# Context attention of the second layer: scores multiplied once, in the turned form, and copied out by ScalarE

**Trace summary.** The page is one execution under the profiler, slowest core; times in us unless marked ns, Lnnn a source line. Parts: engine busy times, 40 slices in busy tenths (PEclk is TensorE's granted clock), DMA queues, the critical chain, the costliest instruction groups (busy, mean ns, idle before and its releaser), DMA issues. The chain is left out here.

```text
span 3930.3 us, 76548 instructions
## 1 busy us (share of the span) xinstructions
PE 3826.5 (97%) x31486; PEld 2846.4 (72%) x31486; DVE 2304.9 (59%) x4840; ACT 1210.3 (31%) x3125; POOL 1296.6 (33%) x1085
## 2 busy tenths in 40 slices
PE   8999999999999999999999999999999999999997
PEld 5777777777777777867756556677777777777785
DVE  4555555555555555545554414577777777776557
ACT  3223223222222322224433221222332332333444
POOL 2020202011010202002222022477787777783222
PEclk9999999999999999999999999999999999999999
DMA  4111122212111212110131473112112112101100
GB/s 151 65 56 64 65 65 65 65 54 76 44 65 48 82 44 76 55 71 23 40 117 48 149 265 124 57 35 57 55 43 57 56 41 58 51 20 31 37 2 22
DMA packets 159845, 254.98 MB, mean 65 GB/s; under 512 B 28112, under 2 KB 66640, under 8 KB 157712
## 3 DMA queue, kind: packets, MB, share of 16 engines
q1 hardware_dynamic: 121872, 188.15, 14.6%
q0 software_dynamic: 13104, 47.98, 3.5%
q10 hardware_dynamic: 24528, 13.96, 1.9%
HBM read 216.97 MB, written 33.10 MB: 64 GB/s over the span
## 5 line engine op out<-in xcount | busy, mean ns | idle before, releaser
L581 PE MATMUL swishmax_attended<-swishmax_weights_t,swishmax_context 128*128 128x128 f32 x4096 | 520.1, 275 | 3.4 <-DVE swishmax_values_t L505 3.4
L581 PEld LDWEIGHTS swishmax_attended<-swishmax_weights_t,swishmax_context 128*128 128x128 f32 x4096 | 487.9, 192 | 3.8 <-issue 3.8
L1632 ACT ACTIVATE context_weights_t<-context_weights_t 128x512 f32<-128x512 f32 x512 | 304.5, 628 | 590.9 <-DVE context_weights_t L1702 587.8
L595 PE MATMUL swishmax_bank<-ahead_stream,ahead_w 128*128 128x512 f32 x1024 | 463.9, 596 | 6.7 <-DMA ahead_stream<-in_context_t_dram 6.7
L1621 POOL TENSOR_TENSOR context_partial<-context_partial,context_weights_t 128x512 f32<-128x512 f32 x300 | 382.2, 1274 | 174.4 <-ACT context_weights_t L1632 154.4
L435 ACT ACTIVATE swishmax_xes<-swishmax_score,swishmax_neg_max 128x512 f32<-128x512 f32 x256 | 177.1, 694 | 807.0 <-DVE swishmax_neg_max L470 807.0
L409 POOL TENSOR_TENSOR swishmax_values_t<-swishmax_pair 128x256 f32<-128x256 f32 x32 | 23.3, 728 | 1170.3 <-ACT swishmax_pair L452 1170.1
L1687 DVE TENSOR_REDUCE context_neg_max<-context_score 128x1 f32<-128x512 f32 x512 | 317.7, 682 | 132.3 <-PE context_score L1788 132.1
L581 PE MATMUL swishmax_attended<-swishmax_weights_t,swishmax_sides 128*128 128x128 f32 x3072 | 384.9, 275 | 0.0
L581 PEld LDWEIGHTS swishmax_attended<-swishmax_weights_t,swishmax_sides 128*128 128x128 f32 x3072 | 363.6, 192 | 0.0
L1702 DVE TENSOR_TENSOR context_weights_t<-context_score,context_shift 128x512 f32<-128x512 f32 x512 | 317.3, 681 | 61.2 <-PE context_score L1803 34.4
(11 more groups left out here) (399 smaller groups left out, 6438.1 us busy)
## 6 DMA issues: line engine op xcount, KB each, us to landing
ahead_stream<-in_context_t_dram SPq DMA_DIRECT2D x78, 1024.0 KB, 5.7
swishmax_context<-in_context_dram POOLq DMA_DIRECT2D x32, 1024.0 KB, 5.9
swishmax_down<-_L_xattn_value_down_dram SPq DMA_DIRECT2D x64, 256.0 KB, 4.9
swishmax_up<-in_L_xattn_value_up_dram SPq DMA_DIRECT2D x32, 512.0 KB, 6.0
ahead_values<-ahead_staged SPq DMA_DIRECT2D x14, 1024.0 KB, 9.6
context_values<-ahead_values SPq DMA_DIRECT2D x56, 256.0 KB
experts_w<-in_L_ffn_W_dram SPq DMA_DIRECT2D x16, 512.0 KB
context_shift<-context_minima ACTq DMA_DIRECT2D x32, 256.0 KB, 4.5
```

The source lines that it names most:

```text
L581: last = nc.tensor.matmul(product(i)[:, m, :], side(left, c, k, m), weights_t[:, n % 2, right, k, :], start=c == 0 and k == 0 and m == 0 a ...
L595: last = nc.tensor.matmul(bank_t[:], w_key[:, k, g * P:(g + 1) * P], context_t[:, c, k, :], start=k == 0, stop=k == DC - 1)
L1632: nc.scalar.activation(weights_t[:, n % SLOTS, r], weights_t[:, n % SLOTS, r], ACT.Exp).then_inc(exped, 1)
```

**Timings so far.**

| | before |
|---|---|
| time, median of three runs (lowest, highest) | 3946.37 us (3939.22, 3950.7) |
| the profiled execution: time, span | 3932.24 us, 3930.3 us |
| TensorE busy | 3826.5 us, 97% |
| VectorE busy | 2304.9 us, 59% |
| ScalarE busy | 1210.3 us, 31% |
| GpSimd busy | 1296.6 us, 33% |
| mean granted TensorE clock | 0.989 |
| the part with the change, from the first score product to the last weights | about 2428 to 3648 us of the span |

**Computes.**

```python
# _L1_xattn_ref: B = 8, T = 128 queries, S = 2048 keys, 16 heads of 32
q = query @ Wq.T + bq
k = key @ Wk.T + bk            # key and value are the context
v = value @ Wv.T + bv
...
scores = jnp.einsum('bhtd,bhsd->bhts', q, k) * scale
attn = jax.nn.softmax(scores, axis=-1)     # over the 2048 keys
ctx = jnp.einsum('bhts,bhsd->bhtd', attn, v)
...
return ctx @ Wo.T + bo
```

**Modification.**

- The product "score" is gone. Only "score_t" is left, in the step in which "score" stood. ScalarE copies its four banks into the weights buffer (8 slots in place of 3) ("copy").
- The maxima are taken elementwise with tensor_tensor, over blocks of keys, into `highest` (256 columns for each head). At the end of a unit they are folded to 128 columns a head ("fold"), transposed by TensorE ("turned") and reduced. VectorE reads a score bank once ScalarE has copied it. The first step of a unit takes one operation a head, from copy and bank; the other three take two.
- The shift is added in place in the weights buffer. It comes from a PSUM bank into which ScalarE copies it once a unit ("spread").
- In a unit's first and third step VectorE does the shifts (and "heads") ahead of the maxima, in the second and fourth the maxima ahead of the shifts.
- All keys are made by direct products; pair_a to pair_d and the sums of halves that they need are gone. The ring has two banks in place of three, and "sums" goes to the bank of `attended`.

```diff
...
-    KEYS, VALUES, SLOTS = 13, 12, 3
+    KEYS, VALUES, SLOTS = 5, 12, 8
...
-        picked = s.sb("picked", [P, 4, 2, D])
-        key_sums = s.sb("key_sums", [P, 4, 2, 2, P])
-        first_product = s.sb("first_product", [P, 2, HALF])
-        u2, u3 = (s.sb(n, [P, HALF]) for n in ("u2", "u3"))
+        picked = weights_t[:, SLOTS - 2:].rearrange("p s r k q -> p (s r k q)").rearrange("p (b k d) -> p b k d", k=2, d=D)
+        highest, folded_max = s.sb("highest", [P, HG, HALF]), s.sb("folded_max", [P, HG, P])
         minima_dram = nc.dram_tensor("context_minima", (NU, HG, P), F32, kind="Internal").ap()
-        shift = s.sb("shift", [P, 2, HG, P])
+        shift = s.sb("shift", [P, HG, P])
...
-        neg_max, row_min = s.sb("neg_max", [P, 2, HG, NCH]), s.sb("row_min", [P, HG])
-        bank = [s.ps(f"bank{n}", [P, CH]) for n in range(3)]
+        row_min = s.sb("row_min", [P, HG])
+        bank = [s.ps(f"bank{n}", [P, CH]) for n in range(2)]
+        spread = s.ps("spread", [P, HG, P])
         attended = s.ps("attended", [P, 2, P])
         score = [s.ps(f"score{r}", [P, CH]) for r in range(HG)]
...
         def pe_step(n):
             u, c = divmod(n, NCH)
             b, g = divmod(u, NG)
-            out = [("score", u, c)] * (u < NU) + [("key", u + 1, c)] * (u + 1 < NG) + pair_tiles(n)
-            values = value_tiles(n)
-            out += [("sums", u - 2)] * (c == 2 and u >= 2 and u - 2 not in TALLIED) + values[:len(values) - 1]
-            out += [("score_t", *divmod(n - NCH - 1, NCH))] * (0 <= n - NCH - 1 < NU * NCH) + values[-1:]
+            out = [("score_t", u, c)] * (u < NU) + [("sums", u - 2)] * (c == 2 and u >= 2 and u - 2 not in TALLIED)
+            out += [("key", u + 1, c)] * (u + 1 < NU) + value_tiles(n) + [("turned", u)] * (c == NCH - 1 and u < NU)
             out += [("attend", (n - LAG) // NCH, (n - LAG) % NCH)] * (0 <= n - LAG < NU * NCH)
             out += [("hidden", b + 1)] * (g == 2 and c == 1 and b + 1 < B) + [("query", b + 1)] * (g == 2 and c == 2 and b + 1 < B)
             return out + [("output", b - 1)] * (1 <= b < B - 1 and g == 1 and c == 3) + [("output", B - 2)] * (n == NU * NCH + 1)
...
             u, c = divmod(n, NCH)
             exps = [("exp", *divmod(n - NCH - 1, NCH), r) for r in range(HG)] * (0 <= n - NCH - 1 < NU * NCH)
             minima = [(what, u - 1) for what in ("minima_out", "minima_in")] * (c == 0 and 1 <= u <= NU)
-            out = [("key", u + 1, c)] * (u + 1 < NG) + [("first", t[1], t[2]) for t in pair_tiles(n) if t[0] == "pair_a"]
+            out = [("copy", u, c, r) for r in range(HG)] * (u < NU) + minima[:1] + [("spread", u - 1)] * (c == 1 and 1 <= u <= NU)
             values = value_tiles(n)
-            return minima[:1] + out + values[:len(values) - 1] + exps[:2] + values[-1:] + exps[2:] + minima[1:]
+            out += [("key", u + 1, c)] * (u + 1 < NU) + values[:len(values) - 1]
+            return out + exps[:2] + minima[1:] + values[-1:] + exps[2:]
         def dve_step(n):
             u, c = divmod(n, NCH)
             b, g = divmod(u, NG)
-            out = [("max", u, c, r) for r in range(HG)] * (u < NU) + pair_tiles(n) + [("heads", u - 2)] * (c == 2 and u >= 2)
-            out += [("shift", *divmod(n - NCH - 1, NCH), r) for r in range(HG)] * (0 <= n - NCH - 1 < NU * NCH)
+            maxima = [("max", u, c)] * (u < NU) + [("fold", u)] * (c == NCH - 1 and u < NU)
+            shifts = [("shift", *divmod(n - NCH - 1, NCH), r) for r in range(HG)] * (0 <= n - NCH - 1 < NU * NCH)
+            heads = [("heads", u - 2)] * (c == 2 and u >= 2)
+            out = maxima + shifts if c == NCH - 1 else shifts + heads + maxima if c == 0 or c == 2 else maxima + shifts
             out += [("minima", u)] * (c == NCH - 1 and u < NU)
...
-        ring = SharedRing(bank, [t for t in pe_steps if t[0] not in ("score", "score_t", "attend")],
+        ring = SharedRing(bank, [t for t in pe_steps if t[0] not in ("score_t", "sums", "attend")],
...
-                pool.wait_ge(w_loaded["k"], 16)
-                link(nc.gpsimd.tensor_tensor(key_sums[:, S1], block(0, 1), block(1, 1), ALU.add))
-                link(nc.gpsimd.tensor_tensor(key_sums[:, S2], key_sums[:, S1], block(0, 0), ALU.subtract))
...
-                    t1, t2, t3, t4 = (context_sum(j, i) for i in range(4))
-                    link(nc.gpsimd.tensor_tensor(t1, b12, b11, ALU.subtract))
-                    link(nc.gpsimd.tensor_tensor(t2, b22, t1, ALU.subtract))
-                    nc.gpsimd.tensor_tensor(t3, b22, b12, ALU.subtract)
-                    nc.gpsimd.tensor_tensor(t4, t2, b21, ALU.subtract).then_inc(context_summed, 1)
...
-                    if what == "exp":
+                    if what == "copy":
+                        n, r = u * NCH + t[2], t[3]
+                        act.wait_ge(scored_t, n * HG + r + 1)
+                        if r == 0 and n == SLOTS - 2:
...
+                        nc.scalar.copy(weights_t[:, n % SLOTS, r], score[r][:].rearrange("p (k q) -> p k q", q=P)).then_inc(copied, 1)
+                    elif what == "spread":
+                        act.wait_ge(shift_landed, 16 * (u + 1))
+                        if u:
+                            act.wait_ge(shifted, u * NCH * HG)
+                        nc.scalar.copy(spread[:], shift[:]).then_inc(shift_spread, 1)
+                    elif what == "exp":
                         n, r = u * NCH + t[2], t[3]
...
-                        act.wait_ge(full_d, ring.count(("pair_a", *pair_of(j))))
-                        if j >= 2:
-                            act.wait_ge(out_d, ring.count(("pair_b", *pair_of(j - 2))))
-                        nc.scalar.copy(first_product[:, j % 2], ring.bank(("pair_a", *pair_of(j)))[:, 0:HALF]).then_inc(first_out, 1)
...
                     elif what == "minima_in":
                         act.wait_ge(minima_landed, 16 * (u + 1))
-                        act.dma_start(shift[:, u % 2].rearrange("p r q -> p (r q)"),
+                        if u:
+                            act.wait_ge(shift_spread, u)
+                        act.dma_start(shift[:].rearrange("p r q -> p (r q)"),
                                       broadcast(minima_dram[u].rearrange("r q -> (r q)"))).then_inc(shift_landed, 16)
...
                     elif what == "max":
-                        c, r = t[2], t[3]
-                        dve.wait_ge(scored, (u * NCH + c) * HG + r + 1)
-                        nc.vector.tensor_reduce(neg_max[:, e, r, c:c + 1], score[r][:], AX.X, ALU.max, negate=True).then_inc(maxed, 1)
+                        c = t[2]
+                        n = u * NCH + c
+                        if c == 0 and u:
+                            dve.wait_ge(folded, u)
+                        elif c:
+                            dve.wait_ge(maxed, n * HG)
+                        for r in range(HG):
+                            dve.wait_ge(copied, n * HG + r + 1)
+                            if c == 0:
+                                scores_t = weights_t[:, n % SLOTS, r].rearrange("p k q -> p (k q)")
+                                nc.vector.tensor_tensor(highest[:, r], scores_t[:, 0:HALF], score[r][:, HALF:], ALU.max).then_inc(maxed, 1)
+                            else:
+                                last = nc.vector.tensor_tensor(highest[:, r], highest[:, r], score[r][:, 0:HALF], ALU.max)
+                        if c:
+                            link(last)
+                            for r in range(HG):
+                                nc.vector.tensor_tensor(highest[:, r], highest[:, r], score[r][:, HALF:], ALU.max).then_inc(maxed, 1)
+                    elif what == "fold":
+                        dve.wait_ge(maxed, (u + 1) * NCH * HG)
+                        nc.vector.tensor_tensor(folded_max[:], highest[:, :, 0:P], highest[:, :, P:], ALU.max).then_inc(folded, 1)
                     elif what == "minima":
-                        dve.wait_ge(maxed, (u + 1) * NCH * HG)
-                        nc.vector.tensor_reduce(row_min[:], neg_max[:, e], AX.X, ALU.min).then_inc(minima_set, 1)
+                        t = ("turned", u)
+                        dve.wait_ge(full_d, ring.count(t))
+                        nc.vector.tensor_reduce(row_min[:], ring.bank(t)[:].rearrange("p (r k) -> p r k", k=P), AX.X, ALU.max, negate=True).then_inc(minima_set, 1)
+                        dve.wait_ge(minima_set, u + 1)
+                        dve.sem_inc(out_d, 1)
                     elif what == "shift":
                         c, r = t[2], t[3]
                         n = u * NCH + c
-                        dve.wait_ge(scored_t, n * HG + r + 1)
+                        dve.wait_ge(copied, n * HG + r + 1)
                         if c == 0 and r == 0:
-                            dve.wait_ge(shift_landed, 16 * (u + 1))
...
-                        nc.vector.tensor_tensor(weights_t[:, n % SLOTS, r], score[r][:].rearrange("p (k q) -> p k q", q=P),
```

(130 more changed lines are left out.)

36 lines of the change are left out of this document (removed).

**Predicted.** TensorE was taken to set the pace, busy 1203 of 1220 us. Its work falls 172 - 15 - 20 = 137 us; with 20 us charged for waits, about 117 us less: 3829 us, between 3800 and 3872.

**Outcome.** New time over old: 0.9969, so close to no change.

The changed kernel took 3925.43 us (median of 16 runs, 3917.89 to 3935.05), the kernel before 3940.45 us (16 runs, 3930.07 to 3950.7). The ratio is 0.9969, 95% interval 0.9959 to 0.9978: faster by 0.3%, 15 us, small but clear of the noise, where 117 us had been forecast (3829 against the 3946.37 of the first three runs).

The account below looks back on a forecast made before the run.

Parts of the forecast that it names:

- TensorE sets the pace before: Changed part, kernel before: TensorE busy 1203 of 1220 us, about 9.2 us for each of 133 steps; VectorE and ScalarE have room.
- TensorE's work falls by 137 us: Changed part: 172 us of score product removed, 15 us of keys and 20 us of turning added; step about 8.1 us.
- the keys: Direct key tiles on TensorE, 3.78 us against 3.54 us paired: 112 tiles cost at most 27 us more, likely 15.
- Turning the maxima: Transposes of the maxima on TensorE: 128 at 0.16 us, 20 us added.
- The prices on VectorE and ScalarE: Per operation: ScalarE copies and exponentials 0.63 us; VectorE shifts 0.68 us, maxima 0.42 us.
- Both fit: ScalarE at 6.0 us a step and VectorE at about 27 of a unit's 32.5 us stay within TensorE's pace.
- The 20 us charged for waits: Time added for the tight third step of each unit and for waits of the two-bank ring: 20 us.
- The tight third step: A unit's third step: VectorE's shifts, heads and eight maxima end 0.5 to 1 us after TensorE wants the score banks.
- The way to the other side: Product-copy-maxima chain and ScalarE's wait at the minima's round trip stretch steps to 9.6 us, near 4000 us; slower: chance 0.04.

**Why the prediction was wrong.**

The change takes one of two score products from TensorE, gives ScalarE a copy of every score tile and makes VectorE's maxima wait for that copy. The work comes in 32 units of four steps each, and once a unit the negated maxima go to DRAM and come back spread over all partitions (the shift). The forecast was 3829 us, 117 us less than before; measured were 3925.4 us, 15 us less.

- **TensorE sets the pace before: right.** It was busy for 1203 of 1220 us of the changed part.
- **TensorE's work falls by 137 us: too much.** With the round trip of the minima taken out of the way (each unit shifted by the minima of the unit before it, all other work kept) TensorE was busy for 1085.8 us from the first score product to the last product with the weights, against 1204.5 us before: 119 us less. The term with the miss is the keys, forecast at 15 us more, at most 27. The paired products were priced from one of their four rows, 169.9 us for 336 matmuls, 3.54 us a tile; but records of the four rows overlap. Taken together their 784 matmuls kept TensorE busy for 370.9 us, 3.31 us a tile, against 3.70 us for a direct tile in the kernel without the round trip: 44 us more for 112 tiles. Turning the maxima cost 19.5 us, forecast 20. The rest, 11 us less, lies in the other rows and in the overlaps between rows.
- **The prices on VectorE and ScalarE: right.** A shift took 0.68, a 256-column maximum 0.42, a copy 0.60 us, and neither engine was full: 809 and 681 of 1220 us.
- **"Both fit": the step that failed.** It compared sums of busy time and left out where in its fixed list ScalarE waits. Once a unit the list holds a wait for the minima to reach DRAM and, a step later, one for the shift to come back. The trip to DRAM took 9.9 us on average (8.3 to 11.4, from one issue to the next), more than a 7.5 us step, and the way back 4.8 us more (median). Before, the same trip took 10.2 us and did no harm that shows (3.1 us of waits on TensorE in 900 us, none behind a DMA): ScalarE's only work behind it was exponentials, value and key copies that TensorE did not need soon, and VectorE took its maxima from PSUM without ScalarE. The change put ScalarE's copies between the product and the maxima, so the wait now lies on the loop that frees the score banks. Copies of a unit's second step began 4.3 us late. The second and third steps took 9.6 and 11.0 us, against 7.7 and 9.5 us with the round trip out of the way; the first (7.5 us) and the fourth (9.5 us) were the same in both kernels.

The main cause of the outcome is this wait, and its size is measured: without it the kernel took 3822.35 us, 103 us below the changed kernel and close to the forecast. With both transfers moved to SyncE's queue, and the data still making the same trip, it took 3854.63 us. So 71 us of the 103 were ScalarE's queue standing between the two transfers. The other 32 us are the difference between these two kernels, in which ScalarE waited 80.2 us and 18.8 us for the shift to land: it arrives after ScalarE wants it. The Trainium skill, PSUM — Partial Sum Buffer, section "Engine vs sequencer instructions", says that ScalarE's queue is strictly first in, first out; the trace agrees: a value copy with no DMA among its inputs stood for up to 6.2 us behind the wait for the minima.

- **The 20 us charged for waits: the term that was mis-sized most.** The tight third step had been priced at 0.5 to 1 us a unit. In the kernel without the trip's wait TensorE was idle 0.4 us in that step and its score product there took 1.37 us in place of 1.17, so that estimate fits; what the term left out is the 103 us of the trip. Taking the maxima ahead of the shifts in every step, in the changed kernel, gave 3928.36 us, no difference, but there TensorE waited for VectorE's heads instead (17.3 us in place of 0.4 in 900 us). That VectorE's order was not the cause is shown by the kernel without the trip's wait, which keeps the order.
- **A nearness that is partly luck.** The kernel without the trip's wait came out 117 us below the kernel before, just as forecast. Behind that stand two misses of opposite sign: TensorE's work fell by 119 and not 137 us, and its idle time rose by about 5 us (17 before, 21 of 1107 us there) where 20 us had been charged.
- **The way to the other side was seen, and thought too rare.** It named ScalarE standing at this very round trip. The row that was missing was the time from the minima's issue to their landing; only the way back (4.5 us) stands on the page before. In the trace of before the two issues of one unit stand at 3031.03 and 3040.89 us.

The 103 us show up on TensorE in three ways, read against the kernel without the wait. Idle time from the first score product to the last product with the weights is 83 of 1212 us against 21 of 1107, and busy time 1129 against 1086 us. The busy part has two sources. The clock record of the trace has 54 us at 1.2 GHz in this stretch of the changed kernel, in 13 pieces, against 10 us in 2 (24 us in 4 before); 44 us at half pace cost an estimated 22 us. The score products took 190.6 us against 170.7, stretched by banks that came free one by one and by that clock. The sum, 62 + 22 + 20, counts the clock's share of the score products twice.

For reference, ScalarE's part of a unit in the kernel before, in which the wait between the issues harms nobody (start, us, count, idle before):

```profile
3031.03 0.38 ACTq L1642 DMA_DIRECT2D context_minima<-context_row_min  x1
3031.24 0.62 ACT L1632 ACTIVATE context_weights_t<-context_weights_t 128x512 f32<-128x512 f32 x1
3034.49 0.37 ACT L1639 COPY context_first_product<-context_bank 128x256 f32<-128x256 f32 x1 [2.63 <-PE context_bank L1868]
3037.98 1.23 ACT L1632 ACTIVATE context_weights_t<-context_weights_t 128x512 f32<-128x512 f32 x2 [3.12 <-DVE context_weights_t L1702]
...
3040.89 0.33 ACTq L1645 DMA_DIRECT2D context_shift<-context_minima  x1
3046.06 1.23 ACT L1632 ACTIVATE context_weights_t<-context_weights_t 128x512 f32<-128x512 f32 x2 [5.39 <-DVE context_weights_t L1702]
```

ScalarE waits mostly for VectorE here. The second transfer goes out 9.9 us after the first, at 3040.89; the trace records the last landing of the minima at 3040.87.

**What to carry to other kernels.**

When a change puts an engine into the loop that frees a buffer, go through that engine's whole list for waits on something slow, above all DMA: busy sums do not show them, and a wait that was free while the engine was off the critical path can cost a good part of its length afterwards: here 103 us, 3.2 us for each of 32 waits of some 10 us. Time a round trip in steps of the kernel as it will be, not as it was: ten microseconds were about one step before and more than one after. A transfer whose second half waits for its first belongs in the queue of an engine that has nothing urgent behind it.

**What was not expected of the hardware.**

A transfer of 2 KB, the negated maxima of one unit in runs of 4 bytes, took 8.3 to 11.4 us from its issue on ScalarE's queue until the next transfer that waited for it went out, and 8.2 to 10.6 us (9.3 on average) on SyncE's queue, where nothing else stood between. The broadcast of the same numbers back to 128 partitions, 256 KB, landed in 4.8 us (median). The Trainium skill, DMA: Bandwidth & Descriptors, section "Rules for kernel authors", says that a non-contiguous last dimension is lowered to one descriptor per element, which would make 512 of them here. The trace agrees: behind each of the 32 issues in the changed kernel stand 528 packets of 4 bytes on the queue, one for each of the 512 numbers and 16 more. They start within 3.4 us of the issue; the last landing is recorded after 9.8 us on average. Where SyncE issues both transfers, ScalarE's queue (q10) loses 21504 packets, 672 a unit, the 528 and those of the broadcast. The queue's rows in the changed kernel and in that one:

```profile
q10 hardware_dynamic: 24528, 13.96, 1.7%
q10 hardware_dynamic: 3024, 5.51, 0.6%
```

While such a transfer was under way, TensorE's signal that its score product was done came late in 14 of the changed kernel's 32 units, by 1.1 to 4.1 us, at about the time of the transfer's last landing; TensorE itself had begun its next products on time. In the other steps, with no such transfer under way, the signal came within 0.02 us; in the kernel before it was late in 4 of 32 units, by at most 1.1 us. These runs show that the two go together in time, not why.
